# A gated cross-attention and feed-forward block: elementwise work of GpSimd moved to VectorE and ScalarE

## The chip, the cores and the metric

The kernel runs on one core of a Trainium2 chip. Its engines are called here by short names: PE (TensorE, matrix products), DVE (VectorE), ACT (ScalarE), POOL (GpSimd) and SP (SyncE, which only issues the transfers). Each has its own list of instructions, and semaphores order them against each other. The metric is the device time of one execution in microseconds.

## The reference, cut to what matters

There are 4 images of 1024 rows by 256 channels and, for each, 77 context rows. A row is normalised, attends with 16 heads to the 77 context rows, and the result plus the normalised row is normalised again (`y`), scaled by gamma and beta and added to the row with a gate. The feed-forward part then normalises the row, quantises it to 8 bits by its own largest value, multiplies by ternary weights to 1024 hidden channels, runs a convolution of three taps along the rows, applies SiLU, quantises each row of the hidden values by its largest, and multiplies back to 256 channels.

```python
x = x + tanh(g_xattn) * xattn(layernorm(x), ctx, ...)   # ends in (out - mu) * rsqrt(var + eps) * gamma + beta
h = bit_linear(layernorm(x), w1)                        # act_quant: round(x * 127 / max|x|) / scale
h = silu(depthwise_conv1d(h, conv_w, conv_b))
x = x + tanh(g_ffn) * bit_linear(h, w2)
```

## The kernel before, in words

The rows of an image come in 8 tiles of 128 (`t`, and the slots `s` are counted the same way). Every engine's program is a loop over images `b` and slots `s`, written out by hand: in slot `s` of image `b` the scores of tile `s` are computed, the probabilities of tile `s - 1` are turned and mixed with the values, and the rows of tile `s - 2` are finished on POOL. No planner orders the work; the order in each engine's `slot` function is the order on the chip.

The feed-forward part of image `f = b - 1` runs beside the attention of image `b`. The hidden channels lie in 8 tiles `j` of 128 channels by 1024 rows in `Z`. In slots 2 to 5 PE computes two hidden tiles a slot into two PSUM banks; ACT takes them out with the middle tap (L772), and DVE adds the left tap (L1167) and the right tap in two halves (L1174), after which PE may overwrite the banks. ACT then computes tanh of half of each tile (L781). SiLU is finished from it as `Z * (tanh + 1)`: on DVE in one instruction for the odd tiles (L1216), on POOL in a multiply (L549) and an add (L551) for the even ones. Largest values over the channels follow (L1232). In slots 0 and 1 of image `b = f + 2` the hidden tiles are multiplied by the rows' scales: tiles 0 to 5 on DVE with an 8-bit result (`quantise`, L1251), which ACT widens to bf16 (L818); tiles 6 and 7 on POOL in fp32 (`scaled`, L556), which ACT rounds in two steps by adding and taking off a large constant (L821, L823). Then PE multiplies back (`down`, L1714) and DVE adds the result to the rows (L1258). The feed-forward part of image 2 ends after the slots of image 3, and that of image 3 in a tail with its own functions (names beginning with `last_`, L1183, L1187).

The row that attention ends in is `y`. DVE adds the mixed values to the normalised row and takes mean and variance (`y_rows`, L1122 to L1131) at the end of a slot. POOL finishes it one slot later in `gated`: the power of the variance (L570), `(y - mean) * rstd` (L573), gamma (L576), beta (L578) and the sum with the row (L587). The semaphore of that sum, `x1_ready`, is what DVE's row statistics (`row_stats`, L1087) of the same tile wait for, in the middle of the slot. POOL also normalises the next tile's rows (`xn`, L535), multiplies the probabilities by the reciprocal sums (L564) and takes the rows' power (L521).

All loads and stores go through SP's queue.

Of the kernel before, what the change touches and what calls it, by code (L numbers as in the profile page):

```python
# [5 lines left out]
def flamingo_gated_block(  # L6
# [34 lines left out]
    ALU = mybir.AluOpType  # L41
# [21 lines left out]
    EPS = 1e-5  # L63
    CONSTS = 9
    MAGIC = 12582912.0
# [5 lines left out]

    QUANT_DVE = [0, 1, 2, 3, 4, 5]
    QUANT_POOL = [6, 7]
    WIDEN = [0, 6, 1, 2, 7, 3, 4, 5]
    SILU_POOL = [0, 2, 4, 6]
    SILU_DVE = [1, 3, 5, 7]
    VO_ACT = [8, 9]
# [8 lines left out]
    with stack:  # L86
# [47 lines left out]
        magic = sb("magic", [P, 1])  # L134
        minus_magic = sb("minus_magic", [P, 1])
        minus_half = sb("minus_half", [P, NT])
# [115 lines left out]
        yn_ready = sem("yn_ready")  # L252
        yn_gamma = sem("yn_times_gamma")
        yn_beta = sem("yn_plus_beta")
# [13 lines left out]
        tanh_done = sem("tanh_done")  # L268
        silu_step = sem("silu_step")
        silu_pool = sem("silu_pool")  # L270
        silu_dve = sem("silu_dve")
# [8 lines left out]
        z_scale_sb = sem("z_scale_in_sbuf")  # L280
        z_scaled = sem("z_scaled")
        z_round = sem("z_rounded")
        z_quant = sem("z_quantised")
# [93 lines left out]
        def silu_done(eng, f, j):  # L377

            if j in SILU_POOL:
                wait(eng, silu_pool, f, SILU_POOL.index(j), len(SILU_POOL))  # L380
            else:
                wait(eng, silu_dve, f, SILU_DVE.index(j), len(SILU_DVE))

# [104 lines left out]
        def _(pool):  # L488
# [3 lines left out]
            pool.memset(magic[:, :], MAGIC).then_inc(consts, 1)  # L492
            pool.memset(minus_magic[:, :], -MAGIC).then_inc(consts, 1)
            pool.memset(k_blk[:, :, :], 0.0).then_inc(consts, 1)
# [49 lines left out]

            def silu(f, j):

                wait(pool, tanh_done, f, j, NF)
                th = tanh_of(j)
                pool.tensor_tensor(th, th, Z[:, z_row(j), :], ALU.mult).then_inc(silu_step, 1)  # L549
                wait(pool, silu_step, f, SILU_POOL.index(j), len(SILU_POOL))  # L550
                pool.tensor_tensor(Z[:, z_row(j), :], Z[:, z_row(j), :], th, ALU.add).then_inc(silu_pool, 1)  # L551

            def scaled(f, j):

                wait(pool, z_scale_sb, f, 0, 1)
                pool.tensor_tensor(Z[:, z_row(j), :], Z[:, z_row(j), :], zmax[:, :], ALU.mult).then_inc(z_scaled, 1)  # L556

            def normalise(b, t, g):
# [7 lines left out]
            def gated(b, t):  # L566

                yt, xt = y[:, t % 3, :], X[:, b % 2, t, :]
                wait(pool, y_var_ready, b, t, NT)
                pool.tensor_tensor(y_rstd[:, t % 2, :], y_var[:, t % 2, :], minus_half[:, 0:1], ALU.pow)\  # L570
                    .then_inc(y_rstd_ready, 1)
                wait(pool, y_rstd_ready, b, t, NT)
                pool.tensor_scalar(yt, yt, y_mv[:, t % 2, 0:1], y_rstd[:, t % 2, :], ALU.subtract, ALU.mult)\  # L573
                    .then_inc(yn_ready, 1)
                wait(pool, yn_ready, b, t, NT)
                pool.tensor_tensor(yt, yt, gamma_g, ALU.mult).then_inc(yn_gamma, 1)  # L576
                wait(pool, yn_gamma, b, t, NT)
                pool.tensor_tensor(yt, yt, beta_g, ALU.add).then_inc(yn_beta, 1)  # L578
                wait(pool, yn_beta, b, t, NT)
                if t % (NT // 2) == 0:  # L580

                    if b >= 2:
                        pool.wait_ge(out_stored[2 * t // NT], 16 * (b - 1))
                    elif b == 1 and t == 0:
                        late_waits(pool, len(LATE) - 1)
                        late_waits(pool, len(LATE) - 2)
                pool.tensor_tensor(xt, x_rows[:, t, :], yt, ALU.add).then_inc(x1_ready, 1)  # L587

            def slot(b, s):
# [7 lines left out]
                elif b:  # L597
                    gated(b - 1, NT - 2 + s)
                if feed and 3 <= s <= 6:
                    silu(b - 1, 2 * (s - 3))  # L600
                if s == 0 and b >= 2:
                    for j in QUANT_POOL:
                        scaled(b - 2, j)
                if s == 0 and feed:
# [20 lines left out]

            dequantised_rows(B - 1, 0)
            scaled(B - 2, QUANT_POOL[0])
            gated(B - 1, NT - 2)
            scaled(B - 2, QUANT_POOL[1])
            gated(B - 1, NT - 1)  # L630
# [5 lines left out]
        def _(act):  # L636
# [124 lines left out]
            def middle(f, j):  # L761

                if f:

                    wait(act, qT_ready, f - 1, max(WIDEN.index(k) for k in (j, min(j + 1, NF - 1))), NF)
                if j == NF - 1 and f < B - 1:
# [57 lines left out]

            def first_slot(b):
# [144 lines left out]
        def _(dve):  # L970
# [146 lines left out]
            def y_rows(b, t):  # L1117
# [5 lines left out]
                if t + 1 < NT:  # L1123
# [201 lines left out]
            def slot(b, s):  # L1325
# [557 lines left out]
```

## Time and profile before

| | us |
|---|---|
| three runs | 627.91, 627.97, 629.85 |
| their median | 627.97 |
| the profiled execution | 629.37 |
| its span, first to last instruction | 627.60 |

The profile is one execution. Its page has the busy time of each engine, the span in slices, the chain of work that ended last, and the costliest groups of instructions by line. The trace behind it answers for any window: the timeline of an engine, with the idle time ahead of an instruction and what ended it in brackets, and the busy time of each engine by stretch with the clock that was granted to PE (1.00 is 2.4 GHz). In the page as a whole PE is busy for 84% of the span, DVE for 72%, ACT for 68% and POOL for 61%; these are averages over stages with different limits. "issue" as the end of an idle time means that the profile shows nothing that the engine waited for.

### The profile page before, as it was taken

The numbers are of one execution on the slowest core, as the hardware profiler recorded it, in microseconds if no ns is written. First come the engines' busy times: TensorE is split into PE (matmuls) and PEld (weight loads), VectorE is DVE, ScalarE is ACT, GpSimd is POOL, SyncE is SP. The second block draws the span as 40 slices with busy tenths as digits, with TensorE's granted clock in tenths as the row PEclk, the third lists the DMA queues.
The fourth block names the chain that finished last, engine by engine and source line by source line (L and its number), as shares of the span: only waits on it lengthen the run. The fifth ranks groups of instructions, "written<-read, shape, count | busy, mean of one in ns | idle before, by whom it ended". The sixth has DMA issues, their size and how long they took to land.

```text
span 627.6 us, 9256 instructions
## 1 busy us (share of the span) xinstructions
PE 529.5 (84%) x2783; PEld 442.2 (70%) x2783; DVE 454.6 (72%) x987; ACT 424.2 (68%) x1514; POOL 384.9 (61%) x392
## 2 busy tenths in 40 slices
PE   4978998699989978997998887988999877678965
PEld 3666886588777767876887766867877766656754
DVE  1254654736477898987677989985878999558986
ACT  1345757477788767679698767788687757565553
POOL 2042588745769897588469888584698994850000
PEclk9978999899999998898999989998999998869978
DMA  7600000100100010000200010001100000001002
GB/s 268 222 1 1 2 2 0 35 1 2 34 0 2 1 34 0 2 2 32 70 2 1 1 34 1 1 1 65 38 1 1 2 1 1 0 1 68 1 1 68
DMA packets 13098, 15.62 MB, mean 25 GB/s; under 512 B 1442, under 2 KB 12025, under 8 KB 13049
## 3 DMA queue, kind: packets, MB, share of 16 engines
q1 hardware_dynamic: 13049, 15.03, 7.1%
q8 instruction: 23, 0.38, 0.2%
q14 instruction: 26, 0.21, 0.1%
HBM read 10.83 MB, written 4.19 MB: 24 GB/s over the span
## 4 chain that ended last, share of the span: by engine, by line
PE 38%; DVE 34%; ACT 16%; issue 10%; DMA 1%; POOL 1%; SPq 0%; DVEq 0%; ACTq 0%
PE pS L1609 8%; ACT E L734 6%; PE pS L1596 6%; DVE Z L1167 4%; DVE smax L1110 4%; DVE Z L1174 4%; PE pH L1637 4%; DVE Z L1216 3%; PE pH L1714 3%; PE pS L1550 3%; DVE Z L1232 2%; PE pT L1580 2%; DVE tanh_buf L1232 2%; PE pT L1562 2%; PE pS L1656 2%
## 5 line engine op out<-in xcount | busy, mean ns | idle before, releaser
L734 ACT ACTIVATE E<-pS,smax 128x77 f32<-128x77 f32 x512 | 160.9, 355 | 16.9 <-DVE smax L1110 16.7
L1609 PE MATMUL pS<-vo_sb,pT_sb 128*128 128x256 f32 x640 | 156.1, 384 | 2.4 <-ACT pT_sb L691 2.4
L564 POOL TENSOR_TENSOR E<-E,srec 128x462 f32<-128x462 f32 (+1 forms) x96 | 86.6, 915 | 105.4 <-DVE srec L1115 104.4
L1609 PEld LDWEIGHTS pS<-vo_sb,pT_sb 128*128 128x128 f32 x640 | 118.0, 192 | 19.8 <-ACT pT_sb L691 5.2
L734 ACT ACTIVATION_READ_ACCUMULATOR E<-pS,smax 128x1 f32 x512 | 120.5, 236 | 0.0
L1596 PE MATMUL pS<-qk_hi,xT_hi 128*128 128x462 f32 (+1 forms) x192 | 77.1, 405 | 8.4 <-DVE xT_lo L1061 7.9
L691 ACT ACTIVATE pT_sb<-pT 128x512 f32<-128x512 f32 (+1 forms) x96 | 52.5, 547 | 33.6 <-PE pT L1580 33.6
L1110 DVE TENSOR_REDUCE smax<-pS 128x6 f32<-128x462 f32 (+1 forms) x96 | 55.1, 575 | 19.6 <-PE pS L1596 19.1
L1596 PE MATMUL pS<-qk_lo,xT_hi 128*128 128x462 f32 (+1 forms) x192 | 68.8, 362 | 0.0
L1580 PE MATMUL pT<-ident,E 128*128 128x128 f32 x320 | 54.3, 287 | 13.6 <-ACT vo_sb L725 5.8
L1580 PEld LDWEIGHTS pT<-ident,E 128*128 128x128 f32 x320 | 41.4, 147 | 28.2 <-ACT pT_sb L691 7.8
L1637 PE MATMUL pH<-uT_hi,w1T 128*128 128x512 f32 x96 | 44.2, 460 | 18.5 <-DVE Z L1174 17.6
L772 ACT ACTIVATE Z<-pH,vecs,cw 128x512 f32<-128x512 f32 x48 | 37.3, 790 | 31.4 <-PE pH L1637 30.7
L1596 PE MATMUL pS<-qk_hi,xT_lo 128*128 128x462 f32 (+1 forms) x192 | 53.7, 361 | 0.0
L1596 PEld LDWEIGHTS pS<-qk_hi,xT_hi 128*128 128x128 f32 x192 | 38.1, 198 | 13.1 <-DVE xT_lo L1061 9.7
L573 POOL TENSOR_SCALAR y<-y,y_mv,y_rstd 128x256 f32<-128x256 f32 x32 | 41.1, 1285 | 3.4
L535 POOL TENSOR_SCALAR xn<-x_rows,mv,rstd 128x256 f32<-128x256 f32 x32 | 42.3, 1321 | 1.0 <-DVE y L1122 0.9
L1562 PE MATMUL pT<-wo_sb,v_blk 128*128 128x256 f32 x136 | 35.8, 404 | 6.0 <-DVE xT_lo L1061 3.0
L1596 PEld LDWEIGHTS pS<-qk_lo,xT_hi 128*128 128x128 f32 x192 | 38.0, 198 | 2.5
L1637 PE MATMUL pH<-uT_lo,w1T 128*128 128x512 f32 x96 | 38.7, 404 | 0.0
L1596 PEld LDWEIGHTS pS<-qk_hi,xT_lo 128*128 128x128 f32 x192 | 36.0, 196 | 3.3
L551 POOL TENSOR_TENSOR Z<-Z,tanh_buf 128x1024 f32<-128x1024 f32 x12 | 36.9, 3073 | 0.9
(192 smaller groups left out, 1194.6 us busy)
## 6 DMA issues: line engine op xcount, KB each, us to landing
x_rows<-in_x SPq DMA_DIRECT2D x8, 512.0 KB, 3.5
out<-X SPq DMA_DIRECT2D x8, 512.0 KB, 2.9
Z<-in_L_xattn_Wk SPq DMA_DIRECT2D x1, 1024.0 KB, 5.6
Z<-in_L_xattn_Wv SPq DMA_DIRECT2D x1, 1024.0 KB, 6.7
Z<-in_L_xattn_Wq SPq DMA_DIRECT2D x1, 1024.0 KB, 8.9
wo_sb<-in_L_xattn_Wo SPq DMA_DIRECT2D x1, 1024.0 KB, 6.4
Z<-in_L_ffn_w SPq DMA_DIRECT2D x1, 1024.0 KB, 7.2
X<-in_L_ffn_w SPq DMA_DIRECT2D x1, 1024.0 KB, 9.5
```

The lines of the kernel that those rows point to most:

```text
L535: pool.tensor_scalar(xn[:, t % NX, 1:1 + D], x_rows[:, t, :], mv[:, 0, t, 0:1], rstd[:, 0, t:t + 1], ALU.subtract, ALU.mult).then_inc(xn_r ...
L564: pool.tensor_tensor(e, e, r, ALU.mult).then_inc(probs_ready, 1)
L573: pool.tensor_scalar(yt, yt, y_mv[:, t % 2, 0:1], y_rstd[:, t % 2, :], ALU.subtract, ALU.mult)\
L691: nc.scalar.activation(pT_sb[:, k0:k0 + nk, :].rearrange("p k r -> p (k r)"), t_bank(("p", b, t, c))[:, 0:nk * P], ACT.Copy).then_inc(p_co ...
L734: last = nc.scalar.activation(E[:, t % 2, h * NK:(h + 1) * NK], pS[:, g, at:at + NK], ACT.Exp, bias=smax[:, t % 2, h:h + 1], accum_out=ssu ...
L772: nc.scalar.activation(Z[:, z_row(j), cols], pH[:, cols], ACT.Identity, bias=vecs[:, 3 * NJ + j:3 * NJ + j + 1], scale=cw[:, j, 1:2])\
L1110: nc.vector.tensor_reduce(smax[:, t % 2, heads(g)], pS[:, g, 0:w].rearrange("p (h k) -> p h k", k=NK), AX, ALU.max, negate=True).then_inc( ...
L1562: last = nc.tensor.matmul(t_bank(use)[:, 0:D], v_blk[:, j % NV, at:at + P], wo_sb[:, j, :], start=(j == js[0]), stop=(j == js[-1]))
L1580: last = nc.tensor.transpose(tile_of(t_bank(use), k, P), tile_of(E[:, t % 2, :], k0 + k, P), ident[:, :])
L1596: last = nc.tensor.matmul(pS[:, g, 0:w], rows, keys_[:, m, c0:c0 + w], start=(n == 0), stop=(n == 5))
L1609: last = nc.tensor.matmul(pO[:, 0:D], pT_sb[:, k0 + k, :], vo_sb[:, k0 + k, :], start=(k0 + k == 0), stop=(k0 + k == NKT - 1))
L1637: last = nc.tensor.matmul(pH[:, h * BANK:(h + 1) * BANK], w1T[:, m, j * P:(j + 1) * P], part[:, m, h * HALF:(h + 1) * HALF], start=(m == 0 ...
```

## The change

All SiLUs are done by DVE: tile `j - 2` in slots 3 to 6 stands after the slot's second scores' maximum, ahead of the row statistics. All eight tiles are quantised to 8 bits by DVE, five of them in a row in slot 1, and ACT widens all eight in the order 0 to 7 (before: 0, 6, 1, 2, 7, 3, 4, 5). The mean and gamma of `y` are applied by DVE right after y's variance, in one instruction; POOL is left with the multiply by the reciprocal deviation, beta and the sum. A constant of POOL's start goes. The waits for tiles in `middle`, `last_middle`, `last_widen` and `hidden_max` count in the new order.

```diff
 def silu_done(eng, f, j):
-    if j in SILU_POOL:
-        wait(eng, silu_pool, f, SILU_POOL.index(j), len(SILU_POOL))
-    else:
-        wait(eng, silu_dve, f, SILU_DVE.index(j), len(SILU_DVE))
+    wait(eng, silu_dve, f, j, NF)
...
 # POOL
-def silu(f, j):
-    wait(pool, tanh_done, f, j, NF)
-    th = tanh_of(j)
-    pool.tensor_tensor(th, th, Z[:, z_row(j), :], ALU.mult).then_inc(silu_step, 1)
-    wait(pool, silu_step, f, SILU_POOL.index(j), len(SILU_POOL))
-    pool.tensor_tensor(Z[:, z_row(j), :], Z[:, z_row(j), :], th, ALU.add).then_inc(silu_pool, 1)
-def scaled(f, j):
-    wait(pool, z_scale_sb, f, 0, 1)
-    pool.tensor_tensor(Z[:, z_row(j), :], Z[:, z_row(j), :], zmax[:, :], ALU.mult).then_inc(z_scaled, 1)
...
 def gated(b, t):
...
     wait(pool, y_rstd_ready, b, t, NT)
-    pool.tensor_scalar(yt, yt, y_mv[:, t % 2, 0:1], y_rstd[:, t % 2, :], ALU.subtract, ALU.mult)\
-        .then_inc(yn_ready, 1)
+    wait(pool, y_centred, b, t, NT)
+    pool.tensor_scalar(yt, yt, y_rstd[:, t % 2, :], None, ALU.mult).then_inc(yn_ready, 1)
     wait(pool, yn_ready, b, t, NT)
-    pool.tensor_tensor(yt, yt, gamma_g, ALU.mult).then_inc(yn_gamma, 1)
-    wait(pool, yn_gamma, b, t, NT)
     pool.tensor_tensor(yt, yt, beta_g, ALU.add).then_inc(yn_beta, 1)
...
 def slot(b, s):                       # POOL
-    if feed and 3 <= s <= 6:
-        silu(b - 1, 2 * (s - 3))
-    if s == 0 and b >= 2:
-        for j in QUANT_POOL:
-            scaled(b - 2, j)
...
 # ACT
 def widen(f, j):
-    if j == WIDEN[0]:
+    if j == 0:
         wait(act, ffn_out, f - 1, NT - 1, NT)
-    if j in QUANT_DVE:
-        wait(act, z_quant, f, QUANT_DVE.index(j), len(QUANT_DVE))
-        nc.scalar.activation(qT[:, j, :], z8(j), ACT.Copy).then_inc(qT_ready, 1)
-        return
-    wait(act, z_scaled, f, QUANT_POOL.index(j), len(QUANT_POOL))
-    nc.scalar.activation(Z[:, z_row(j), :], Z[:, z_row(j), :], ACT.Identity, bias=magic[:, :]).then_inc(z_round, 1)
-    wait(act, z_round, f, QUANT_POOL.index(j), len(QUANT_POOL))
-    nc.scalar.activation(qT[:, j, :], Z[:, z_row(j), :], ACT.Identity, bias=minus_magic[:, :]).then_inc(qT_ready, 1)
+    wait(act, z_quant, f, j, NF)
+    nc.scalar.activation(qT[:, j, :], z8(j), ACT.Copy).then_inc(qT_ready, 1)
...
 # DVE
 def y_rows(b, t):
...
     nc.vector.tensor_scalar(y_var[:, t % 2, :], y_mv[:, t % 2, 1:2], EPS, None, ALU.add)\
         .then_inc(y_var_ready, 1)
+    nc.vector.scalar_tensor_tensor(yt, yt, y_mv[:, t % 2, 0:1], gamma_g, ALU.subtract, ALU.mult)\
+        .then_inc(y_centred, 1)
...
 def second_slot(b):                   # DVE
     softmax_max(b, 1, 0)
     if b >= 2:
-        for j in (3, 4, 5):
+        for j in range(3, NF):
             quantise(b - 2, j)
     softmax_max(b, 1, 1)
...
 def slot(b, s):                       # DVE
...
     softmax_max(b, s, 1)
+    if feed and 3 <= s <= 6:
+        silu(f, j - 2)
     if feed and s == 6:
         hidden_max(f, 0, 0)
...
 # DVE, after the last image's slots
     quantise(B - 2, 5)
+    quantise(B - 2, 6)
+    quantise(B - 2, 7)
     row_stats(1, B - 1, NT - 1)
```

## Rows read from the trace of the kernel before

**Rows 1.** The page's part 4: the chain that ended last, by engine.

```profile
PE 38%; DVE 34%; ACT 16%; issue 10%; DMA 1%; POOL 1%; SPq 0%; DVEq 0%; ACTq 0%
```

**Rows 2.** The windows view, three slots: stretch, length, busy time of engines, PEclk.

```profile
192.28:206.85 14.57, 13.01 (x68) 10.95 (x67) 11.27 (x22) 11.55 (x43) 13.33 (x12) 1.00 0.01 2
206.85:221.40 14.55, 13.03 (x67) 10.97 (x67) 13.03 (x22) 11.53 (x43) 12.34 (x11) 1.00 0.00 1
221.40:239.65 18.25, 15.10 (x67) 12.04 (x67) 16.13 (x30) 11.53 (x43) 16.21 (x16) 0.91 0.09 29
```

**Rows 3.** DVE's timeline: start, length (us), engine, line, operation, idle before.

```profile
197.42 0.42 DVE L1087 BATCH_NORM_STATS2 stats<-X 128x6 f32<-128x256 f32 x1 [1.45 <-issue]
...
198.14 2.64 DVE L1216 SCALAR_TENSOR_TENSOR Z<-Z 128x1024 f32<-128x1024 f32 x1
...
206.85 1.28 DVE L1167 SCALAR_TENSOR_TENSOR Z<-pH,cw,Z 128x1023 f32<-128x1023 f32 x1 [0.44 <-ACT Z L772]
...
478.30 0.42 DVE L1087 BATCH_NORM_STATS2 stats<-X 128x6 f32<-128x256 f32 x1 [1.43 <-issue]
```

**Rows 4.** The timeline of POOL in slot 3 of image 1.

```profile
196.63 0.74 POOL L587 TENSOR_TENSOR X<-x_rows,y 128x256 f32<-128x256 f32 x1
197.33 2.37 POOL L549 TENSOR_TENSOR tanh_buf<-tanh_buf,Z 128x1024 f32<-128x1024 f32 x1
...
206.38 1.22 POOL L535 TENSOR_SCALAR xn<-x_rows,mv,rstd 128x256 f32<-128x256 f32 x1
```

**Rows 5.** The groups by line and form: names, shapes, count, busy us, mean ns.

```profile
L573 POOL TENSOR_SCALAR y<-y,y_mv,y_rstd 128x256 f32<-128x256 f32 x32 | 41.1, 1285 | 3.4
...
L576 POOL TENSOR_TENSOR y<-y,row_bc 128x256 f32<-128x256 f32 x32 | 24.9, 777 | 2.7
...
L1216 DVE SCALAR_TENSOR_TENSOR Z<-Z 128x1024 f32<-128x1024 f32 x9 | 23.8, 2645 | 0.0
...
L818 ACT ACTIVATE qT<-Z 128x1024 bf16<-128x1024 int8 x15 | 15.2, 1049 | 0.0
L542 POOL TENSOR_SCALAR u<-u,aback 128x256 f32<-128x256 f32 x32 | 14.9, 483 | 24.7 <-ACT u L750 24.7
...
L1258 DVE SCALAR_TENSOR_TENSOR X<-pH,deq,X 128x256 f32<-128x256 f32 x24 | 11.2, 481 | 15.6 <-PE pH L1714 15.6
...
L1251 DVE TENSOR_TENSOR qT<-Z 128x1024 int8<-128x1024 f32 x3 | 3.7, 1225 | 4.9 <-ACT Z L810 4.9
```

**Rows 6.** The timeline of PE in slot 3 of image 1.

```profile
203.01 0.50 PE L1637 MATMUL pH<-uT_hi,w1T 128*128 128x512 f32 x1 [1.56 <-DVE Z L1174]
```

**Rows 7.** The timeline of all engines, image 2, end of slot 0.

```profile
288.39 1.22 POOL L535 TENSOR_SCALAR xn<-x_rows,mv,rstd 128x256 f32<-128x256 f32 x1
...
289.06 1.22 DVE L1251 TENSOR_TENSOR Z<-Z 128x1024 int8<-128x1024 f32 x1
```

**Rows 8.** The timeline of DVE in images 0 and 3.

```profile
109.67 0.42 DVE L1087 BATCH_NORM_STATS2 stats<-X 128x6 f32<-128x256 f32 x1 [4.24 <-issue]
...
512.53 1.83 DVE L1102 TENSOR_SCALAR minus_mean<-mv 128x5 f32<-128x5 f32 x1
```

**Rows 9.** The timeline of all engines, image 2, slot 1.

```profile
292.31 0.63 ACT L725 ACTIVATE vo_sb<-pT 128x256 f32<-128x256 f32 x2
...
295.73 0.64 DVE L1110 TENSOR_REDUCE smax<-pS 128x6 f32<-128x462 f32 x1 [2.70 <-PE pS L1596]
```

**Rows 10.** The timeline of DVE in the tail.

```profile
539.64 4.52 DVE L1251 TENSOR_TENSOR Z<-Z 128x1024 int8<-128x1024 f32 x2
...
548.73 0.42 DVE L1087 BATCH_NORM_STATS2 stats<-X 128x6 f32<-128x256 f32 x1 [2.22 <-issue]
...
558.39 0.75 DVE L1183 SCALAR_TENSOR_TENSOR Z<-pS,cw,Z 128x511 f32<-128x511 f32 x1
```

**Rows 11.** The timeline of ACT in slot 3 of image 1.

```profile
204.25 0.78 ACT L772 ACTIVATE Z<-pH,vecs,cw 128x512 f32<-128x512 f32 x1 [1.55 <-PE pH L1637]
```

More of the change, by code:

```diff
@@ L63, in flamingo_gated_block @@
     EPS = 1e-5
-    CONSTS = 9
+    CONSTS = 8
     MAGIC = 12582912.0
     HALF = S // 2
[L72 to L76, printed above, removed]
     VO_ACT = [8, 9]
@@ L134, in flamingo_gated_block @@
         magic = sb("magic", [P, 1])
-        minus_magic = sb("minus_magic", [P, 1])
         minus_half = sb("minus_half", [P, NT])
@@ L252, in flamingo_gated_block @@
         yn_ready = sem("yn_ready")
-        yn_gamma = sem("yn_times_gamma")
+        y_centred = sem("y_centred_times_gamma")
         yn_beta = sem("yn_plus_beta")
@@ L268, in flamingo_gated_block @@
         tanh_done = sem("tanh_done")
-        silu_step = sem("silu_step")
-        silu_pool = sem("silu_pool")
         silu_dve = sem("silu_dve")
@@ L280, in flamingo_gated_block @@
         z_scale_sb = sem("z_scale_in_sbuf")
-        z_scaled = sem("z_scaled")
-        z_round = sem("z_rounded")
         z_quant = sem("z_quantised")
@@ L492, in _ @@
             pool.memset(magic[:, :], MAGIC).then_inc(consts, 1)
-            pool.memset(minus_magic[:, :], -MAGIC).then_inc(consts, 1)
             pool.memset(k_blk[:, :, :], 0.0).then_inc(consts, 1)
@@ L626, in _ @@
             dequantised_rows(B - 1, 0)
-            scaled(B - 2, QUANT_POOL[0])
             gated(B - 1, NT - 2)
-            scaled(B - 2, QUANT_POOL[1])
             gated(B - 1, NT - 1)
@@ L763, in middle @@
                 if f:
-                    wait(act, qT_ready, f - 1, max(WIDEN.index(k) for k in (j, min(j + 1, NF - 1))), NF)
+                    wait(act, qT_ready, f - 1, min(j + 1, NF - 1), NF)
                 if j == NF - 1 and f < B - 1:
@@ L786, in last_middle @@
                 if h == 0:
-                    wait(act, qT_ready, B - 2, max(WIDEN.index(k) for k in (j, min(j + 1, NF - 1))), NF)
+                    wait(act, qT_ready, B - 2, min(j + 1, NF - 1), NF)
                 wait(act, hid_done, B - 1, n, 2 * NF)
@@ L801, in last_widen @@
                 n = h * NF + j
-                wait(act, z_quant, B - 1, n, len(QUANT_DVE))
+                wait(act, z_quant, B - 1, n, NF)
                 if n == 0:
@@ L836, in first_slot @@
                 if b >= 2:
-                    widen(b - 2, WIDEN[0])
+                    widen(b - 2, 0)
                 value_block(b, 3)
@@ L843, in first_slot @@
                 if b >= 2:
-                    widen(b - 2, WIDEN[1])
+                    widen(b - 2, 1)
                 value_block(b, 7)
@@ L847, in first_slot @@
                     for n in range(2, 5):
-                        widen(b - 2, WIDEN[n])
+                        widen(b - 2, n)
                 value_rows(b, 8)
@@ L851, in first_slot @@
                 if b >= 2:
-                    widen(b - 2, WIDEN[5])
-                    widen(b - 2, WIDEN[6])
+                    widen(b - 2, 5)
+                    widen(b - 2, 6)
                 p_copy(b, 0, 0)
                 if b >= 2:
-                    widen(b - 2, WIDEN[7])
+                    widen(b - 2, 7)
             def slot(b, s):
@@ L925, in _ @@
             p_copy(B - 1, NT - 1, 2)
-            widen(B - 2, WIDEN[0])
-            widen(B - 2, WIDEN[1])
+            widen(B - 2, 0)
+            widen(B - 2, 1)
             for n in range(3):
                 u_high(B - 1, n)
-            widen(B - 2, WIDEN[2])
+            widen(B - 2, 2)
             last_middle(0, 0)
-            widen(B - 2, WIDEN[3])
-            widen(B - 2, WIDEN[4])
+            widen(B - 2, 3)
+            widen(B - 2, 4)
             last_middle(0, 1)
-            widen(B - 2, WIDEN[5])
+            widen(B - 2, 5)
             last_middle(0, 2)
-            widen(B - 2, WIDEN[6])
-            widen(B - 2, WIDEN[7])
+            widen(B - 2, 6)
+            widen(B - 2, 7)
             last_silu(0, 0)
@@ L1225, in hidden_max @@
                     if half == 0:
-                        wait(dve, z_quant, f - 1, len(QUANT_DVE) - 1, len(QUANT_DVE))
-                        wait(dve, z_scaled, f - 1, len(QUANT_POOL) - 1, len(QUANT_POOL))
+                        wait(dve, z_quant, f - 1, NF - 1, NF)
                 if half:
@@ L1246, in quantise @@
             def quantise(f, j):
-                if j == QUANT_DVE[0]:
+                if j == 0:
                     wait(dve, z_scale_sb, f, 0, 1)
                 else:
-                    wait(dve, z_quant, f, j - 1, len(QUANT_DVE))
+                    wait(dve, z_quant, f, j - 1, NF)
                 nc.vector.tensor_tensor(z8(j), Z[:, z_row(j), :], zmax[:, :], ALU.mult).then_inc(z_quant, 1)
```

## The prediction

> **What bounds the kernel now.** I read the chain of waits first. TensorE (PE) has 38% of it, VectorE (DVE) 34%, ScalarE (ACT) 16%, "issue" 10% and GpSimd (POOL) 1% [rows 1]: taking work off POOL pays only where another engine waits for POOL, and work added to DVE may cost.
>
> Then the windows. I cut slots 3, 4 and 5 of image 1 at the start of DVE's left tap (L1167): 14.57, 14.55 and 18.25 us [rows 2]. PE is busy 13.01 of slot 3 and 13.03 of slot 4, so some 1.5 us is all that such a slot can lose. In slot 5 PE is busy only 15.10 of 18.25.
>
> Then the timelines of slot 3, engine by engine. DVE stands 1.45 us before the row statistics at 197.42. The profile says "issue", but POOL's last gated step, X at 196.63 for 0.74 us, ends at 197.37: DVE waits for POOL [rows 3, 4]. Six slots (3 and 4 of images 1 to 3) have this wait; the last shows 1.43. At 198.14 DVE starts its SiLU, which takes 2.64 us. POOL's SiLU multiply began at 197.33 and ends at 199.70; a 1024-wide DVE pass of about 1.07 us begun then ends at 200.77, where the SiLU's record ends. So the two exclude each other over two-input SBUF work. Nine DVE SiLUs of this form take 2645 ns on average, where a DVE multiply of that width alone takes 1225 ns [rows 5]. Last, PE stands 1.56 us at 203.01, and DVE's right tap, which is behind both delays, ends that [rows 6]. In slots 3 and 4 the bound is thus DVE, held twice by POOL, with PE 1.5 us behind.
>
> **The change, part by part.** Images are numbered 0 to 3; minus is time saved.
>
> *SiLUs 0, 2, 4, 6 to DVE (three images).* POOL loses 12 pairs of large multiplies. DVE gains 12 passes, just ahead of the row statistics, where it now stands waiting. I price each at 1.20 us (the 1225 ns less overlap). The old SiLU no longer meets a POOL multiply: 2.64 becomes 1.24, so -1.40.
>
> *Gated rows.* POOL's subtract-and-multiply with two pointer operands (L573, 1285 ns) becomes a multiply with one. That form isn't in the trace; bounds are 0.48 (L542, one pointer) and 1.29 (no gain) [rows 5]; I take 0.5, the row with one pointer. The gamma multiply (777 ns [rows 5]) goes too, so x1 is ready some 1.6 us earlier, at 195.8 in the slot shown. DVE reaches the row statistics at 195.97 + 1.20 = 197.17: the wait is gone with 1.4 us to spare, or 0.6 if the multiply stays at 1.29. POOL's new wait for the centred row holds nothing up: DVE wrote that row one slot earlier, and behind it stand only the rest of the gated row and the normalisations.
>
> *Mean and gamma on DVE.* 32 passes of 128x256 at the end of y's statistics. Uncontended, the nearest row is 481 ns (L1258) [rows 5], 0.40 with overlap. The pass starts beside POOL's xn (206.38, 1.22 us [rows 4]), and what that costs is not shown directly. Lower end 0.40; upper end 0.40 + 1.22 = 1.6. The nearest case: a DVE multiply began 0.67 into an xn (289.06 against 288.39) and both took their usual 1.22 [rows 7], so the later part of xn blocks nothing. I take 0.5.
>
> The Trainium skill (SBUF — State Buffer, "Who interferes with whom") says that a DVE instruction with two SBUF inputs contends with a GpSimd instruction that reads SBUF, and that the later one blocks for the other's whole instruction. By that each pass would cost the 1.6, which is a rival below; the pair in [rows 7] speaks against "whole".
>
> Sum by stage:
> - Slot 3, images 1 to 3: DVE -1.45 + 1.20 - 1.40 = -1.65; PE's idle allows -1.55. The centring pass is hidden, since DVE waits 0.44 for ACT there [rows 3]. 3 x -1.55 = -4.65.
> - Slot 4: a row maximum fills that idle, so the pass shows: -1.65 + 0.50 = -1.15, three times -3.45.
> - Slot 5: the x1 wait is shorter (0.44), so -0.44 + 1.20 - 1.40 = -0.64. In images 1 and 2 a small DVE step held by POOL's multiply is freed as well (an estimate from the 1.83 us step in [rows 8], a third of it at most): about -0.5, and the pass is hidden by a wait for ACT: 2 x -1.1 = -2.2. In image 3 the pass shows: -0.15.
> - Slot 6: no x1 wait to fill: +1.20 - 1.40 - 0.4 (a held step again) + 0.50 = -0.1, twice -0.2. In image 3 the 128x5 step at 512.53 takes 1.83 us beside POOL's multiply [rows 8] and is on the chain: -1.75 in all.
> - Image 0 has no SiLU. The pass shows at four places, +2.0; the longest wait for x1 (4.24 at 109.67 [rows 8]) is shorter by 1.2; the head of image 1, which waits for x1 too, gains 0.45: together +0.35.
>
> *Tiles 6 and 7.* ACT's two widening steps of some 1.15 each (their sum, an estimate from the 1049 ns of a single one and their wider input) become one of 1049 ns [rows 5], about -1.25 twice in each of images 2 and 3. But widening 3 and 4 now stand ahead of the value rows at 292.31 [rows 9], and their products start only at 289.06 [rows 7], 0.5 earlier once DVE is freed: 288.55 + 2 x 1.25 + 1.05 = 292.1. Five products end near 294.8, before the scores for which DVE waits until 295.73 [rows 9]. So -0.1 each, -0.2; bounds -1.0 and +1.5 each, the latter if DVE's backlog shows. In the tail DVE's two products take 4.52 us beside POOL's, and then 2.22 are lost on x1 [rows 10]; both go, some -3.0 at PE's next start. But products 6 and 7 (2.5) then stand ahead of the taps at 558.39 [rows 10]: I keep -0.5, bounds -2 and +1.5.
>
> Sum: -4.65 - 3.45 - 2.2 - 0.15 - 0.2 - 1.75 + 0.35 - 0.2 - 0.5 = -12.75. The profiled execution took 629.37 us, 1.77 around a span of 627.60, and would take 616.62; the median of the runs shown, 627.97, is 1.40 lower, so 615.2. What is late next: PE in slots 3 and 4, DVE in slots 5 to 7.
>
> **Rivals.**
> - *PE's clock stays up* (more gain). In slot 5 the granted clock is 0.91, in slots 3 and 4 it is 1.00, and the same 67 matmuls are busy 15.10 instead of 13.03 [rows 2]. PE idles there for longer than in slots 3 and 4; with that idle cut to their 1.5 it may stay up. Three quarters of the 2.07, in images 1 and 2: -3.2 more, 612.0.
> - *ACT takes DVE's place* (less gain). For: ACT is free only at 202.70, where its idle of 1.55 begins [rows 11], and by my sum its next input comes at that very moment. Half of the gain of slots 3 and 4 (4.0) and the 2.2 of slot 5 would be lost: 621.4. Against: ACT is busy 11.5 of a slot [rows 2].
> - *The centring pass waits for the whole of xn.* 1.1 more at the ten places where it shows (two in each of three images, four in image 0): +11, 626.2. For: it starts within 0.1 us of xn. Against: [rows 7].
> - *DVE's SiLU is slow by itself* (the other side). If 2.64 were its own price with both inputs in SBUF, 24 SiLUs would cost 24 x 1.42 = 34 more than counted: 649. It decides from 1.22 + 12.75 / 24 = 1.75 us a SiLU. For: every record has that length. Against: the record shown ends where POOL's multiply plus one pass would, and another two-input pass of that width takes 1225 ns [rows 5].
>
> **How the numbers follow.** Forecast 0.52, clock 0.15, ACT 0.18, whole xn 0.08, slow SiLU 0.05, and 0.02 for a backlog in images 2 and 3 past its bound. Under 0.3% (1.9 us) the runs can't be told from no change. Faster takes the first three less 0.01 for an ACT case that leaves nothing: 0.84. "Whole xn" is mostly within 0.3%: same 0.09. Slower 0.07. The range runs from 610 (the clock case with 2 us more from the tail) to 625 (the ACT case with the backlog bound in both images and 0.6 from the tail).
>
> **What would show it.** Right: all 24 SiLUs on DVE near 1.2 us; no "issue" wait ahead of the row statistics in slots 3 and 4; these slots near 13.0 and 13.4 us, with PE's idle gone from the first; POOL's remaining y multiply near 0.5; the centring pass under 0.8. Wrong: SiLUs above 1.75; the centring pass at 1.2 to 1.6; ACT without idle in slots 3 and 4 while PE still waits; in images 2 and 3 the second scores' maximum late behind five products.

## The result, and the profile after

The changed kernel took 619.02 us (median; 618.32 to 620.57), the kernel before 627.94 (627.87 to 629.85): a ratio of 0.985, 95% interval 0.983 to 0.988, or 8.9 us less. The forecast was 615.2. The profiled execution took 619.21 with a span of 617.4, 10.2 us less than before's 627.6; the forecast's sum of the stages had been 12.75.

The stages, each from the start of a slot's first row maximum on DVE to the next slot's, in us; the forecast's terms beside them:

| Stage | before | after | measured | forecast |
|---|---|---|---|---|
| start to slot 3 of image 1 | 193.48 | 196.01 | +2.53 | +0.35 |
| slot 3, images 1 to 3 | 43.70 | 39.83 | -3.87 | -4.65 |
| slot 4, images 1 to 3 | 43.70 | 42.00 | -1.70 | -3.45 |
| slot 5, images 1 and 2 | 36.50 | 31.00 | -5.50 | -2.2 |
| slot 5, image 3 | 15.50 | 14.92 | -0.58 | -0.15 |
| slot 6, images 1 and 2 | 27.96 | 28.06 | +0.10 | -0.2 |
| slot 6, image 3 | 13.88 | 12.25 | -1.63 | -1.75 |
| slot 7, images 1 and 2 | 28.90 | 29.48 | +0.58 | 0 |
| slots 0 to 2, images 2 and 3 | 114.69 | 115.80 | +1.11 | -0.2 |
| slot 7 of image 3 to the end | 109.25 | 108.03 | -1.22 | -0.5 |

So a sum that came out 2.6 us from the span's change hides larger errors of both signs: slot 5 of images 1 and 2 gave 3.3 more than forecast, slots 3 and 4 together 2.5 less, the start 2.2 less, slots 0 to 2 of images 2 and 3 1.3 less. That the sum came so near is in part luck. Slots 0 and 1 of images 2 and 3 are called the heads below.

The chain of the changed kernel by engine (the page's part 4), which answers to [rows 1]:

```profile
DVE 42%; PE 38%; ACT 13%; issue 5%; DMA 1%; SPq 0%; DVEq 0%; ACTq 0%
```

"issue", where the waits of DVE for POOL in slots 3 and 4 are counted, fell from 10% to 5%, and DVE rose from 34% to 42%. The windows of slots 3, 4 and 5 of image 1, cut at the same left tap as [rows 2], with the same columns:

```profile
194.82:208.08 13.26, 12.99 (x67) 10.95 (x67) 11.81 (x23) 11.54 (x43) 7.01 (x9) 1.00 0.01 2
208.08:222.10 14.02, 13.74 (x74) 11.59 (x73) 13.94 (x24) 12.27 (x43) 6.80 (x9) 1.00 0.00 1
222.10:237.60 15.50, 13.17 (x65) 10.51 (x64) 15.39 (x33) 11.14 (x43) 8.23 (x11) 1.00 0.10 34
```

In slot 3 PE is now busy nearly throughout (12.99 of 13.26). In slots 4 and 5 it is DVE: 13.94 of 14.02, 15.39 of 15.50. In slot 5 PEclk went from 0.91 to 1.00. POOL is busy half of each.

The groups by line and form; mean ns stands behind the busy time. They answer to [rows 5]:

```profile
L547 POOL TENSOR_SCALAR y<-y,y_rstd 128x256 f32<-128x256 f32 x32 | 30.4, 949 | 3.4
...
L1091 DVE SCALAR_TENSOR_TENSOR y<-y,y_mv,row_bc 128x256 f32<-128x256 f32 x32 | 19.2, 600 | 0.0
L1176 DVE SCALAR_TENSOR_TENSOR Z<-tanh_buf,Z 128x1024 f32<-128x1024 f32 x12 | 17.7, 1478 | 0.0
...
L1176 DVE SCALAR_TENSOR_TENSOR Z<-Z 128x1024 f32<-128x1024 f32 x9 | 10.9, 1210 | 0.0
```

The old SiLUs fell from 2645 ns to 1210, as forecast. The new ones (from tanh_buf) are at 1478 in the mean, and POOL's multiply at 949 where 0.5 us was taken. The timelines of DVE and of POOL in slots 3 and 4 of image 1 say why:

```profile
198.42 1.74 DVE L1176 SCALAR_TENSOR_TENSOR Z<-tanh_buf,Z 128x1024 f32<-128x1024 f32 x1
200.09 0.42 DVE L1045 BATCH_NORM_STATS2 stats<-X 128x6 f32<-128x256 f32 x1
...
200.81 1.21 DVE L1176 SCALAR_TENSOR_TENSOR Z<-Z 128x1024 f32<-128x1024 f32 x1
...
207.57 0.47 DVE L1091 SCALAR_TENSOR_TENSOR y<-y,y_mv,row_bc 128x256 f32<-128x256 f32 x1
...
221.29 0.90 DVE L1091 SCALAR_TENSOR_TENSOR y<-y,y_mv,row_bc 128x256 f32<-128x256 f32 x1
```

```profile
196.51 0.94 POOL L547 TENSOR_SCALAR y<-y,y_rstd 128x256 f32<-128x256 f32 x1
197.53 0.74 POOL L549 TENSOR_TENSOR y<-y,row_bc 128x256 f32<-128x256 f32 x1
198.34 0.74 POOL L558 TENSOR_TENSOR X<-x_rows,y 128x256 f32<-128x256 f32 x1
...
207.63 1.52 POOL L521 TENSOR_SCALAR xn<-x_rows,mv,rstd 128x256 f32<-128x256 f32 x1
...
220.28 1.62 POOL L537 TENSOR_TENSOR E<-E,srec 128x462 f32<-128x462 f32 x2 [1.65 <-DVE srec L1073]
```

The wait before the row statistics of [rows 3] is gone (200.09 has no idle), but the new SiLU starts at 198.42, 0.08 behind POOL's sum into X, and its record ends at 200.16: X's end, 199.08, and 1.08 of pass. The Trainium skill (SBUF — State Buffer, "Who interferes with whom") says that a DVE instruction with two SBUF inputs contends with a GpSimd instruction that reads SBUF, and that the order of issue decides who blocks; here the trace agrees, with 1.74 against 1.21. At 207.57 it is the other way round: the centring pass is first by 0.06 and takes 0.47, and xn takes 1.52 instead of the 1.22 of [rows 4]. At 221.29 the pass is behind POOL's multiply of the probabilities and takes 0.90.

### The profile page after: what moved, and what is told of

It reads as the page before. It is cut to its first block, busy times and chain, and to the rows that moved or that the text cites. A ratio compares the mean times of both kernels' runs of the same rounds, so it can differ in the third digit from the quotient of the medians.

```text
span 617.4 us, 9267 instructions
## 1 busy us (share of the span) xinstructions
PE 527.9 (86%) x2783; PEld 440.1 (71%) x2783; DVE 467.3 (76%) x1037; ACT 418.3 (68%) x1508; POOL 273.8 (44%) x329
## 4 chain that ended last, share of the span: by engine, by line
DVE 42%; PE 38%; ACT 13%; issue 5%; DMA 1%; SPq 0%; DVEq 0%; ACTq 0%
PE pS L1572 8%; PE pS L1559 6%; ACT E L698 6%; DVE Z L1176 5%; DVE smax L1068 4%; DVE Z L1127 4%; DVE Z L1134 4%; DVE Z L1191 4%; PE pH L1677 3%; DVE tanh_buf L1191 3%; PE pT L1525 3%; PE pS L1513 3%; PE pH L1600 2%; PE pT L1543 2%; PE pS L1619 2%
## 5 line engine op out<-in xcount | busy, mean ns | idle before, releaser
L537 POOL TENSOR_TENSOR E<-E,srec 128x462 f32<-128x462 f32 (+1 forms) x96 | 83.2, 878 | 169.3 <-DVE srec L1073 169.3
L521 POOL TENSOR_SCALAR xn<-x_rows,mv,rstd 128x256 f32<-128x256 f32 x32 | 49.3, 1542 | 1.0 <-DVE y L1080 0.9
L1525 PE MATMUL pT<-wo_sb,v_blk 128*128 128x256 f32 x136 | 33.1, 386 | 4.0 <-DVE xT_lo L1019 3.0
L507 POOL TENSOR_TENSOR rstd<-var_eps,minus_half 128x4 f32<-128x4 f32 (+2 forms) x16 | 16.7, 1042 | 42.1 <-DVE var_eps L1061 41.9
L1619 PE MATMUL pS<-last_hi,w1T 128*128 128x2 f32 (+1 forms) x64 | 25.4, 406 | 11.1 <-DVE Z L1147 6.9
```

The costliest lines, as they stand in the source:

```text
L521: pool.tensor_scalar(xn[:, t % NX, 1:1 + D], x_rows[:, t, :], mv[:, 0, t, 0:1], rstd[:, 0, t:t + 1], ALU.subtract, ALU.mult).then_inc(xn_r ...
L537: pool.tensor_tensor(e, e, r, ALU.mult).then_inc(probs_ready, 1)
L1525: last = nc.tensor.matmul(t_bank(use)[:, 0:D], v_blk[:, j % NV, at:at + P], wo_sb[:, j, :], start=(j == js[0]), stop=(j == js[-1]))
L1619: last = nc.tensor.matmul(pairs[n % 2][:, cols], w1T[:, m, j * P:(j + 1) * P], part[:, m, cols], start=(m == 0 and part is last_hi), stop= ...
```

## The experiments

**One part alone.** Three kernels with one part of the change each, and one with two.

```diff
-    SILU_POOL = [0, 2, 4, 6]
-    SILU_DVE = [1, 3, 5, 7]
+    SILU_POOL = []
+    SILU_DVE = [0, 1, 2, 3, 4, 5, 6, 7]
...
+                if feed and 3 <= s <= 6:
+                    silu(f, j - 2)
...
```

> The kernel before with one part of the change: all eight SiLUs on DVE, the rest as before. Theory 1 (parts need each other): x1 still comes at 197.4 of slot 3, because the gated row's gamma step and its two-pointer step stay on POOL; the new SiLU, ahead of the row statistics, then runs beside that gated row and each holds the other, so it takes 2 us or more and the slots 3 and 4 lose only some 0.4 to 0.7 each; with the old SiLU at 1.2 and a part of slot 5: 623 to 625 us (-3 to -5). Theory 2 (the SiLUs carry all of it): only POOL's SiLU pair stood in DVE's way, slots 3 and 4 come to 13.3 and 13.6 and the clock stays up in slot 5: 616 to 618 us (-10 to -12).

```diff
-                pool.tensor_scalar(yt, yt, y_mv[:, t % 2, 0:1], y_rstd[:, t % 2, :], ALU.subtract, ALU.mult)\
+                wait(pool, y_centred, b, t, NT)
+                pool.tensor_scalar(yt, yt, y_rstd[:, t % 2, :], None, ALU.mult).then_inc(yn_ready, 1)
...
-                pool.tensor_tensor(yt, yt, gamma_g, ALU.mult).then_inc(yn_gamma, 1)
...
+                nc.vector.scalar_tensor_tensor(yt, yt, y_mv[:, t % 2, 0:1], gamma_g, ALU.subtract, ALU.mult)\
...
```

> The kernel before with one part of the change: y's mean and gamma on DVE, the rest as before. Theory 1 (a cost alone): x1 is 1.1 us earlier, but POOL's SiLU multiply starts 1.1 earlier too and still meets DVE's SiLU, so slots 3 and 4 gain 0.4 to 0.7 each, and the centring pass shows where DVE is the bound and in image 0 (2.5 us by the trace of the changed kernel): 626 to 629 us (-2 to +1). Theory 2 (the x1 wait is what the slots pay): six waits of 1.45 fall to 0.4 and all of it shows: 621 to 622 us (-6 to -7).

```diff
-    QUANT_DVE = [0, 1, 2, 3, 4, 5]
-    QUANT_POOL = [6, 7]
-    WIDEN = [0, 6, 1, 2, 7, 3, 4, 5]
+    QUANT_DVE = [0, 1, 2, 3, 4, 5, 6, 7]
+    QUANT_POOL = []
+    WIDEN = [0, 1, 2, 3, 4, 5, 6, 7]
...
-                    for j in (3, 4, 5):
+                    for j in range(3, NF):
...
```

> The kernel before with one part of the change: tiles 6 and 7 are multiplied on DVE and widened by ACT in one pass each; SiLUs and gated rows as before. Theory 1 (backlog in images 2 and 3): from the start of the second slot's first row maximum to the start of the third slot's, 24.3 before, it takes 26.3 as in the changed kernel, the slot before it is 1.4 shorter, so +0.7 in each of two images; the tail gives 1.2 back: 627.5 to 629 us (0 to +1). Theory 2 (the loss there is the clock's, not the queue's): the two slots together stay within 0.2 of before, and with the tail 626 to 627 us (-1 to -2).

The fourth is the first two of these diffs together, without the third:

```diff
+    SILU_DVE = [0, 1, 2, 3, 4, 5, 6, 7]
...
+                wait(pool, y_centred, b, t, NT)
+                pool.tensor_scalar(yt, yt, y_rstd[:, t % 2, :], None, ALU.mult).then_inc(yn_ready, 1)
...
```

> The changed kernel with tiles 6 and 7 as before (multiplied on POOL, widened in two steps): SiLUs and centring as changed. Theory 1 (backlog): 1.3 us come back in the two heads, 1.2 are lost in the tail: 618 to 620 us, the same as the changed kernel, and the stretch of the second slot is 24.3 again. Theory 2 (tiles 6 and 7 are a part of the gain): 621 to 623 us.

Beside a kernel before of 628.82 us (626.59 to 631.15) they took 618.36 (SiLUs; ratio 0.984, 0.981 to 0.988), 618.32 (centring; 0.986, 0.981 to 0.992), 627.41 (tiles; 0.998, 0.995 to 1.001) and 616.03 (both; 0.980, 0.976 to 0.984). So SiLUs and centring are worth some 10.5 us each when alone and 12.8 together; for the centring alone both theories had less gain. Without the tiles' part the kernel is 3.0 below the changed one by the medians, where both theories had it the same or slower (the intervals of the two ratios touch); alone, that part can't be told from no change. The stages of each profile, in us, with the granted clock in brackets (the centring column comes from an execution of 624.15 us; the other three of that kernel took 617.83 to 618.63):

| Stage | before | SiLUs | centring | tiles | both | all three |
|---|---|---|---|---|---|---|
| image 0, slots 1 to 6 | 68.89 | 69.02 | 71.70 | 69.02 | 71.83 | 72.17 |
| slot 3, image 1 | 14.56 | 13.98 | 13.75 | 14.57 | 13.28 | 13.27 |
| slot 4, image 1 | 14.56 | 13.98 | 14.49 | 14.57 | 13.98 | 14.01 |
| slot 5, image 1 | 18.25 (0.91) | 15.64 (1.00) | 15.31 (1.00) | 18.07 (0.91) | 15.52 (1.00) | 15.50 (1.00) |
| slots 0, 1, image 2 | 43.62 (0.96) | 43.63 (0.96) | 43.43 (0.96) | 43.39 (0.96) | 41.85 (1.00) | 44.28 (0.92) |
| slots 0, 1, image 3 | 43.62 (0.96) | 43.62 (0.96) | 43.45 (0.96) | 44.08 (0.92) | 43.42 (0.96) | 44.30 (0.92) |

For the SiLUs alone, slots 3 and 4 came as theory 1 had them (0.58 each) and slot 5 as theory 2; for the centring alone both theories missed slot 5. The tiles' part costs in the two heads, 44.28 + 44.30 against 41.85 + 43.42: 3.3 us, more than the backlog theory's 1.3, and with a lower clock. The profiles put that on the clock: where it was 0.96, a head took 42.82 to 43.39 with the tiles' part (five heads, in this order of work) and 43.42 to 43.63 without it (seven); the other seven with the tiles' part ran at 0.92 and took 43.94 to 44.31. PE's longest wait in a head is 4.05 to 4.14 in all twelve and 2.9 without the tiles' part; that this wait is what lowers the clock is not shown.

Most of the reason why 10.5 and 10.5 make 12.8 is slot 5 of images 1 and 2, which is won once, by either part: by the profiles 5.2 us with the SiLUs, 5.9 with the centring and 5.5 with both, which is 5.6 of the 8.2 us that are missing. Slots 5 and 6 of image 3 have another 2.1. PE's longest wait in slot 5 of image 1 shows what the two parts have in common (PE's timelines: the kernel before, SiLUs alone, centring alone):

```profile
234.19 0.50 PE L1637 MATMUL pH<-uT_hi,w1T 128*128 128x512 f32 x1 [2.57 <-DVE Z L1174]
...
231.19 0.53 PE L1637 MATMUL pH<-uT_hi,w1T 128*128 128x512 f32 x1 [1.56 <-DVE Z L1172]
...
230.66 0.50 PE L1637 MATMUL pH<-uT_hi,w1T 128*128 128x512 f32 x1 [1.13 <-DVE Z L1174]
```

**Slot 5 held.** Is it that wait? One DVE pass of 1.47 us more ahead of the right tap brings it back.

```diff
+                if (b, s) in ((1, 5), (2, 5), (3, 3)):
+                    nc.vector.tensor_reduce(held[:, b:b + 1], w1T[:, :, :].rearrange("p d f -> p (d f)")[:, 0:1280].bitcast(f32),
+                                            AX, ALU.max)
                 if pair:
                     right(f, j, 0)
```

> The changed kernel with a reduction of 128x1280 (some 1.5 us) added on DVE ahead of the right tap, in slot 5 of images 1 and 2 and, as a control, in slot 3 of image 3. Theory 1 (in slot 5 the change gained by PE's wait falling from 2.57 to 1.2 us, so that the clock stays up): with the wait back at 2.6 or more the granted clock falls to 0.91 and slot 5 goes from 15.5 to 18.3 or more, nearly twice what was added; the control slot stays at 1.00 and loses 1.2 to 1.5: 625.5 to 627 us. Theory 2 (slot 5 gained by DVE's own time alone): 1.5 each at three places, clock at 1.00: 623 to 624 us.

622.46 us (ratio 0.991, 0.989 to 0.994). The windows of slot 5 of images 1 and 2 and of the control (slot 3 of image 3), from first row maximum to first row maximum, and PE's waits in the first two:

```profile
224.01:242.21 18.20, 14.48 (x65) 11.41 (x63) 16.91 (x34) 11.23 (x42) 8.41 (x11) 0.91 0.10 29
355.10:372.00 16.90, 13.15 (x66) 10.57 (x65) 16.79 (x35) 11.53 (x42) 8.26 (x11) 1.00 0.10 32
457.14:471.80 14.66, 13.02 (x68) 10.98 (x67) 13.20 (x26) 11.54 (x43) 7.02 (x9) 1.00 0.01 2
```

```profile
235.56 0.69 PE L1604 MATMUL pH<-uT_hi,w1T 128*128 128x512 f32 x1 [2.60 <-DVE Z L1135]
...
366.68 0.50 PE L1604 MATMUL pH<-uT_hi,w1T 128*128 128x512 f32 x1 [2.60 <-DVE Z L1135]
```

Half for each theory: the same wait of 2.60 in the same slot, and the clock fell in image 1 and not in image 2. This one pair prices the clock: 18.20 - 16.90 = 1.3 us a slot. So of slot 5's 2.75 some 1.3 is the clock and 1.4 DVE's own, an estimate that takes the slot before the change to be like this pair. Of six PE waits of 2.56 to 2.60 in slot 5 (before, tiles alone, this one) five were followed by the lower level of 1.2 GHz; of the waits up to 1.64 in slots 3 to 5 none. (The three slots lost 5.5 us in that execution; the heads, at a clock of 0.96 here, gave 2.6 back.)

**POOL's multiply.** Two operations instead of one, the constant first and then in the other order.

```diff
-                pool.tensor_scalar(yt, yt, y_rstd[:, t % 2, :], None, ALU.mult).then_inc(yn_ready, 1)
+                pool.tensor_scalar(yt, yt, 0.0, y_rstd[:, t % 2, :], ALU.add, ALU.mult).then_inc(yn_ready, 1)
```

> The changed kernel with POOL's one-operation multiply by y_rstd written as two operations (add the constant 0, multiply by the pointer), which is the form of the 481 ns row. Theory 1 (the form sets the 0.94 us): it takes 0.48, the gated row ends 0.45 earlier, the new SiLU in slots 3 and 4 no longer waits for the whole of X's sum (1.75 becomes 1.2 to 1.35) and those slots lose 0.3 each: 616 to 617.5 us. Theory 2 (a lone instruction of POOL between two waits costs this in any form): it stays at 0.9 and nothing moves: 618.5 to 619.5 us.

```diff
-                pool.tensor_scalar(yt, yt, y_rstd[:, t % 2, :], None, ALU.mult).then_inc(yn_ready, 1)
+                pool.tensor_scalar(yt, yt, y_rstd[:, t % 2, :], 0.0, ALU.mult, ALU.add).then_inc(yn_ready, 1)
```

> The changed kernel with POOL's multiply by y_rstd as two operations in the other order (multiply by the pointer, then add the constant 0). Theory 1 (a single operation is what costs: two take the fast path): 0.48 us and 613 to 616 us, as with the constant first. Theory 2 (a pointer as the first operand is what costs, the constant first is cheap): 0.94 us or more, and 618.5 to 620 us.

614.69 us (ratio 0.979, 0.976 to 0.981) and 615.66 (0.979, 0.974 to 0.984). The groups of the first:

```profile
L547 POOL TENSOR_SCALAR y<-y,y_rstd 128x256 f32<-128x256 f32 x32 | 15.9, 496 | 3.3
L1176 DVE SCALAR_TENSOR_TENSOR Z<-tanh_buf,Z 128x1024 f32<-128x1024 f32 x12 | 15.1, 1260 | 0.0
```

The mechanism of theory 1 both times: 496 and 492 ns instead of 949, the new SiLUs at 1260 and 1258 in the mean (1.28 in slots 3 and 4), these slots at 12.82 and 13.5. The single operation is the slow one, not the pointer's place. The first kernel gained more than the 616 to 617.5 of its theory 1: slots 3 and 4 lost 0.45 to 0.5 each, not 0.3, which is 2.8 of the 4.3 us, and the rest lies, by its profile, in image 0 and in the heads, where the clock was higher (0.93 against 0.82 in slots 4 and 5 of image 0, 0.96 against 0.92 in one head).

**The heads of images 2 and 3.** In the changed kernel, the timeline of all engines in image 2 shows the place:

```profile
286.04 7.20 DVE L1210 TENSOR_TENSOR Z<-Z 128x1024 int8<-128x1024 f32 x5
...
287.43 1.06 ACT L781 ACTIVATE qT<-Z 128x1024 bf16<-128x1024 int8 x1 [2.50 <-DVE Z L1210]
...
288.06 1.58 POOL L558 TENSOR_TENSOR X<-x_rows,y 128x256 f32<-128x256 f32 x1
...
290.06 0.63 ACT L689 ACTIVATE vo_sb<-pT 128x256 f32<-128x256 f32 x2
...
290.48 1.11 PE L1543 MATMUL pT<-ident,E 128*128 128x128 f32 x4 [4.06 <-ACT vo_sb L689]
...
293.94 0.64 DVE L1068 TENSOR_REDUCE smax<-pS 128x6 f32<-128x462 f32 x1 [0.70 <-PE pS L1559]
```

ACT waits 2.50 for product 3, the value rows stand behind it, and PE waits 4.06 for them. I took the value rows out from behind the widenings and the second maximum from behind two of the products.

```diff
                 if b >= 2:
-                    for n in range(2, 5):
-                        widen(b - 2, n)
+                    widen(b - 2, 2)
                 value_rows(b, 8)
                 value_rows(b, 9)
...
-                    for j in range(3, NF):
+                    for j in range(3, 6):
                         quantise(b - 2, j)
                 softmax_max(b, 1, 1)
+                if b >= 2:
+                    for j in range(6, NF):
+                        quantise(b - 2, j)
```

> The changed kernel with another order in the first two slots of images 2 and 3: ACT copies value rows 8 and 9 ahead of widening 3, and DVE takes the second scores' maximum after product 5 instead of after product 7. Theory 1 (the backlog holds PE): PE's wait of 4.06 us there goes to under 1, the maximum comes some 3 us earlier, and the two slots together take 41 to 42.5 us instead of 44.3 in each image: 613 to 616 us (-3 to -6). Theory 2 (the last widened tile sets the end of that stretch anyway, since the down matmuls need all eight): under 0.5 each, 618 to 619 us.

615.92 us (0.981, 0.979 to 0.983). The two slots took 42.70 and 42.29 instead of 44.28 and 44.30, with the clock at 0.96 instead of 0.92. With the old order they took 43.02 and 43.00 at 0.96 (the run with slot 5 held), so by that comparison 0.3 to 0.7 of each gain is the order's and the rest came with the clock. PE's timeline:

```profile
288.33 0.66 PE L1545 MATMUL pT<-ident,E 128*128 128x128 f32 x4
...
296.82 1.38 PE L1679 MATMUL pH<-w2T,qT 128*128 128x256 bf16 x10 [3.32 <-ACT qT L781]
```

Both theories hold a part: the wait of 4.06 is gone, and 3.32 came back ahead of the down matmuls, which need the last widened tile.

**Image 0.** Its gated rows as before, the others as changed.

```diff
+                if b == 0:
+                    pool.tensor_scalar(yt, yt, y_mv[:, t % 2, 0:1], y_rstd[:, t % 2, :], ALU.subtract, ALU.mult)\
...
+                    pool.tensor_tensor(yt, yt, gamma_g, ALU.mult).then_inc(yn_gamma, 1)
...
+                else:
+                    wait(pool, y_centred, b - 1, t, NT)
...
```

> The changed kernel with image 0's gated rows as before (mean, gamma on POOL); images 1 to 3 as changed. Theory 1 (the centring pass costs DVE some 2.5 us and more in image 0, where no SiLU takes the time back): from the second row maximum of slot 1 to the start of slot 7 of image 0 the stretch goes from 72.2 back to 69.0, and 616 to 617 us. Theory 2 (what image 0 lost is the clock's luck, not the pass): within 0.6 of the changed kernel, 618.4 to 619.6 us.

617.78 us (0.983, 0.982 to 0.985): 1.2 less than the changed kernel by the medians, though the intervals of the two ratios overlap. Slots 1 to 6 of image 0 took 69.20, as theory 1 had it, 3.0 less; but slot 0 took 17.05 at a clock of 0.90, where the changed kernel's had taken 15.63 at 1.00, so that 1.3 of it is left in the span. Over all profiles this stretch is 68.85 to 69.20 in the seven kernels without the pass in image 0 and 69.81 to 72.17 in the seven with it. The 69.81 is one of the two kernels with the faster multiply (slots 4 and 5 at a clock of 0.93); the other took 71.85 with those slots at 0.83, and in the 72.17 they are at 0.82. So the pass costs 0.9 there, and up to 3.3 where the clock is lower too. Four kernels without the pass had 0.87 in the same two slots and still took 68.9 to 69.2.

**Towards a faster kernel.** The three edits together:

```diff
+                    wait(pool, y_centred, b - 1, t, NT)
+                    pool.tensor_scalar(yt, yt, 0.0, y_rstd[:, t % 2, :], ALU.add, ALU.mult).then_inc(yn_ready, 1)
...
+                    widen(b - 2, 2)
                 value_rows(b, 8)
...
```

> The changed kernel with three edits at once: the two-operation form of POOL's multiply, the other order in the first two slots of images 2 and 3, and image 0's gated rows as before. Theory 1 (three separate costs): their gains against the changed kernel add up, 4.3 + 3.1 + 1.2 = 8.6 or, with image 0 by its slots (3.0), 10.4: 608.5 to 611 us. Theory 2 (part of each gain was the clock's): 612 to 614 us.

609.49 us (0.967, 0.964 to 0.971), where their gains add up. Next, since DVE is the bound in slots 4 to 7, the pass goes back to POOL for all but the two rows that slots 3 and 4 gate:

```diff
+    CENTRE_DVE = [1, 2]
...
-                if b:
+                if b and t in CENTRE_DVE:
                     nc.vector.scalar_tensor_tensor(yt, yt, y_mv[:, t % 2, 0:1], gamma_g, ALU.subtract, ALU.mult)\
...
```

> As the three edits together, and mean and gamma go to DVE only for rows 1 and 2 of images 1 to 3, which are gated in slots 3 and 4; the other rows' stay on POOL. Theory 1 (in slots 4 to 7 DVE is busy 13.9 to 15.4 of 14.0 to 15.5, so there the pass is pure cost): slots 4 to 7 lose 0.3 to 0.9 each, some 2 an image, 6 in all, and slots 3 and 4 keep 12.8 and 13.0 to 13.5: 603 to 606 us. Theory 2 (POOL's longer gated row then runs into DVE's SiLU in slots 5 and 6, as in the changed kernel's slots 3 and 4, and gives it back): 608 to 611 us.

608.99 us, which can't be told from 609.49. Slot 4 came to 12.81 (from 13.53) and slot 7 to 14.44 (14.73), but slots 5 and 6 stayed at 15.64 and 14.04 (15.51, 14.03), and their new SiLUs took 1.60 and 1.65 (1.21 before): theory 2 in those slots. In the profiles the gain of slots 4 and 7, 2.7 us in all, was lost elsewhere: slots 0 to 2 of images 2 and 3 took 114.42 instead of 111.18, with the heads at a clock of 0.92 and 0.96 instead of 1.00 twice, while PE's longest wait there was 3.4 and 3.3. What lowered the clock stays open. Last, one product earlier and ACT's first exponentials in its wait:

```diff
                     quantise(b - 2, 1)
+                    quantise(b - 2, 2)
                 for i in range(5):
                     value_rows(b, i)
                 if b >= 2:
-                    quantise(b - 2, 2)
+                    quantise(b - 2, 3)
...
+                    exponent(b, 1, 0)
                     for n in range(4, NF):
                         widen(b - 2, n)
```

> As the kernel with mean and gamma on DVE for two rows, and in the first two slots of images 2 and 3 one product more is taken ahead of the second slot (product 2 straight after product 1, product 3 where product 2 was), and ACT takes the first exponentials of slot 1 between widening 3 and 4, where it stands waiting for products. Theory 1 (PE's wait for the last widened tile is DVE's backlog of products): the eighth tile comes 1.2 us earlier, PE's wait of some 3.3 us falls to 2, and the two slots take some 1.2 less in each image, the clock's part left out: 605.5 to 607.5 us. Theory 2 (the first slot has no room on DVE, so its copies of value rows come late by what the second slot gains): 608.5 to 610 us.

606.71 us (603.86 to 607.48; ratio 0.963, 0.958 to 0.969), as theory 1 had it and the lowest median here, 12 us below the changed kernel. PE's wait for the last tile is 2.37 (3.4 before this edit):

```profile
291.14 3.65 PE L1697 MATMUL pH<-w2T,qT 128*128 128x256 bf16 x32 [2.37 <-ACT qT L795]
```

## Why the prediction was right and where it was wrong

- **Right: what bound the slots.** DVE's wait for x1, the SiLU held by POOL's multiply, and PE behind both: the waits went, old SiLUs came to 1.21, slot 6 of image 3 lost 1.63 of the forecast 1.75. With the SiLUs alone moved, the old ones came to 1.21 as well.
- **Mis-sized: POOL's multiply.** "I take 0.5, the row with one pointer": that row has two operations, the new line one, and it took 0.949. The bounds (0.48 to 1.29) held it.
- **Wrong: what that price decides.** "The wait is gone with 1.4 us to spare, or 0.6 if the multiply stays at 1.29" measured the spare at the row statistics. The new SiLU stands ahead of them and needs POOL done at its own start; it met X's sum and took 1.74 and 1.76 in slots 3 and 4, not 1.20. With the multiply at 0.496 these slots are 12.82 and 13.5, -1.74 and -1.04 from 14.56, against the forecast -1.55 and -1.15: the rest of the sum there was sound. Only the floor was not: "some 1.5 us is all that such a slot can lose" took PE's 13.01 us of busy time for it, and slots of 12.82 lost 1.74.
- **Mis-sized: the centring pass in slot 4**, 0.90 for 0.5; it met POOL's probabilities, not xn. And slot 7, where it costs 0.3 an image, had no term.
- **Wrong: slot 5.** The forecast's sum left the clock at 0.91 there; the rival *PE's clock stays up*, at 0.15, is what happened in images 1 and 2. It was priced at 1.6 a slot and is worth 1.3; DVE's own part was 1.4 against 1.1.
- **Wrong: image 0.** The longest wait for x1 was to be "shorter by 1.2": it was (4.24 became 3.08), but the statistics behind it still started later, at 110.09 instead of 109.67. The four-place cost of 2.0 had no part for the clock.
- **Wrong: the heads.** "Five products end near 294.8, before the scores": that slot began 3.01 earlier than before, so this is 291.8, and they ended at 293.24; they began 0.5 later than counted and took 1.44 each beside POOL's gated row, not 1.25. With the widenings ahead of the value rows, which the prediction named and let pass, PE's wait was 4.06 instead of 2.90, and the clock of the two slots was 0.92 instead of 0.96. The bound of +1.5 an image held.
- **The other rivals.** ACT did not take DVE's place: it still idles in slots 3 and 4 (busy 11.54 of 13.26 and 12.27 of 14.02). "Whole xn" would have made the pass 1.6; it was 0.60 in the mean. The SiLU is not slow by itself (1.21 wherever POOL is out of its way).
- **Luck.** The forecast of 615.2 came within 3.8 us of 619.02 because slot 5's clock, which stands in the sum at nothing and is worth some 2.6 (an estimate, 1.3 in each of two images), paid for part of the 6.0 that slots 3 and 4, the start and slots 0 to 2 of images 2 and 3 fell short by.
- **Open: the tail.** -1.22 against -0.5, but that stretch ran from 106.6 to 109.8 over all profiles, also in kernels with the same tail, and no run took it apart.

## What to carry over

When an instruction moves to an engine that shares SBUF access with another, price it at the moment at which it will start, against what the other engine is then doing; a spare that is measured at the next wait says nothing of it. A wait of PE can have a second price in the clock, as five of six such waits had in slot 5 here: two edits that each remove the same wait win it once, so single gains need not add up. And take a price from a row of the same form, number of operations included.

## What the runs showed of the hardware

On 128x256, a POOL tensor_scalar with one operation and a pointer took 949 ns, with a second operation that changes nothing 496 and 492 ns, and with two pointers and two operations 1285 (the kernel before). PE's wait of 2.60 us in slot 5 was followed by the lower clock once and not the other time in one execution, and that was worth 1.3 us.
